# Sharing out the node blocks of a graph network between its edge passes: other shares, and a GpSimd add with one wait less

## The chip, the cores and the metric

The kernel runs on one core of a Trainium2 chip. The metric is the device time of one execution in microseconds (us). Engines are named PE (TensorE), DVE (VectorE), ACT (ScalarE), POOL (GpSimd) and SP (SyncE, which here only issues DMAs).

## What is computed

Four graph layers follow each other on 100000 nodes of 128 features with 25000 edges, sorted by destination, each with a residual and a layer norm:

```
x = layernorm(x + L0(x, edge attributes))     # x + softplus-MLP of the summed edge attributes
x = layernorm(x + L1(x, edge weights))        # self and weighted-neighbour products, halved
x = layernorm(x + L2(x))                      # relu(x @ w_s + sum over edges of (x @ w_n)[src])
x = layernorm(x + L3(x))                      # two Chebyshev layers of order 3, relu between
```

Most nodes have no incoming edge. For these every layer is a plain product with weights.

## The kernel before

The work has two kinds. *Node blocks*: 196 blocks of 512 nodes go through all four layers as if they had no edge, and are written to the output. *Edge passes*: the rows of nodes with edges are computed apart, pass after pass, and scattered over the output at the end.

Each engine has a program of its own, written by hand, and runs through the same stretches in the same order: a setup, tgt0, src0, "nodes" (node blocks alone), then six merged passes L1, L2, T1, T2, LH and LA, and LB, the last scatter. `leave` and `enter` make every engine wait at each border for all five. An edge pass works on quads of four tiles, 49 turns (QUADS) and a tail of 2 to 4 (TAIL). In each turn POOL gathers rows with four indirect DMAs, three turns ahead (LEAD) into a ring of four buffers; ACT weights them (not in L2), PE turns them into PSUM, DVE sums them by a scan, and products follow.

A node block's turn is cut in three parts (PARTS), and `node_part(q)` issues part q % 3 of turn q // 3 - 1 on each engine, for blocks at different depth at once. On PE and DVE the parts are:

- part 0: PE p2 (L1563, bank 4), the x3 turn (L1510), p1 (L1563); DVE statistics of y3 (L933), u2 (L1017, from p2), y1 (L1025, from p1);
- part 1: PE h (L1630, four matmuls in two halves) and the y0 turn (L1510); DVE statistics of u2 and y0 (bn0, L933), tmpv (L1044);
- part 2: PE the y1 turn (L1510) and p3 (L1652); DVE off3 (L1059), x3 (L1065) and y3 (L1072, from p3). ACT copies what PE turned into yTa, yTb and yTc (L1237).

POOL makes y0 (L630: x and a constant row added, 128x512, both in SBUF) for the block two ahead. In the stretch alone this is done in part 2, and it waits for y3 of block g - 2, the last DVE work of that part; in the merged passes it is done in part 1, without that wait. Elsewhere in the stretch alone POOL makes 352 table look-ups by indirect DMA (L660, LOOKS_ALONE), dealt over the parts; the other 40 are dealt over L1 and L2.

Of the 603 parts, PARTS x ALONE = 261 are issued alone. Each merged pass takes SEAM_PARTS before its `enter` (the seam, while POOL's first gathers run) and SHARE[p] inside, dealt evenly over its turns. `Plan` lays these out; the numbers are such that nearly every merged turn has one part:

```
    def after(self, p, g):
        return [self.first[p] + q for q in dealt(SHARE[p], g.c, QUADS + TAIL[p])]
```

In merged turns ("shared") node parts use other PSUM banks than alone: y0, y1 and x3 are all turned into bank 0, p2 and p3 share bank 4, p1 and the second half of h share bank 6. PE so waits for y0T_kept ahead of the y1 turn, for y1_made ahead of h's second half, and for y3_made ahead of p2. A turn of a pass first issues its edge work, then its parts. T1 ends its edge work with a turn of agg into bank 7, which ACT copies to oe (lap_kept) before the next turn's xe can be turned there; T2 ends with the product that DVE adds to oe (L1183, near_kept).

Of the kernel before, what the change touches and what calls it, by code (L numbers as in the profile page):

```python
# [22 lines left out]
BLOCKS = -(-NODES // 512)  # L23
# [2 lines left out]
BINS = -(-NODES // P)  # L26
EPS = 1e-5
RING = 4
ALONE = 87
PARTS = 3  # L30
NODE_PARTS = PARTS * (BLOCKS + 5)
MERGED = ("L1", "L2", "T1", "T2", "LH", "LA")
TAIL = {"L1": 4, "L2": 4, "T1": 2, "T2": 3, "LH": 2, "LA": 4}
SEAM_PARTS = 5
SHARE = {"L1": 53, "L2": 53, "T1": 51, "T2": 52, "LH": 51, "LA": 52}
LEAD = 3
LOOKS_ALONE = 352
LOOKS_LATER = 2 * TILES - LOOKS_ALONE
assert TILES == 4 * QUADS and QUADS % 2 == 1 and LOOKS_ALONE >= TILES
assert PARTS * ALONE + sum(SHARE.values()) + SEAM_PARTS * len(MERGED) == NODE_PARTS  # L40


def dealt(total, turn, turns):
    return range(total * turn // turns, total * (turn + 1) // turns)


class Plan:


    def __init__(self):  # L50
        self.seam, self.first, at = {}, {}, PARTS * ALONE
        for p in MERGED:
            self.seam[p] = range(at, at + SEAM_PARTS)
            at += SEAM_PARTS
            self.first[p] = at
            at += SHARE[p]

    def after(self, p, g):
        return [self.first[p] + q for q in dealt(SHARE[p], g.c, QUADS + TAIL[p])]

# [67 lines left out]
def gnn_kernel(nc, x, src, dst, attr, ew, W1, b1, W2, b2, Wself, bself, Wneigh, bneigh, ws, wn, G1, gb1, G2, gb2, out):  # L128
    ctx = ExitStack()
    with ctx:  # L130
# [103 lines left out]
        def signal(name, per):  # L234
            per = per if isinstance(per, dict) else {p: 1 for p in per.split()}
            return Signal(sem(name), per, turns)

        def transfer(name, at_once=2, **n):
# [25 lines left out]
        y3_made, bn3, mv3, rs3, off3_made = (  # L264
            signal(n, "nodes") for n in ("y3_made", "bn3", "mv3", "rs3", "off3_made"))
# [48 lines left out]
        def leave(eng):  # L314
            eng.drain().then_inc(seam, 1)
# [45 lines left out]
        def _(sp):  # L361
# [98 lines left out]
            def x_load(g):  # L460
                if g.inside(BLOCKS):
                    y0_made.wait(sp, "nodes", g, back=RING)
                    sp.dma_start(xin[:, g.r], block_of(x, g)).then_inc(x_in.of(g), 16)

            def node_part(q):
                g, part = Turn(q // PARTS - 1), q % PARTS
                g4 = g.less(4)
                if part == 0:
                    x_load(g.less(-4))
                if part == 1 and g4.inside(BLOCKS):  # L470
                    final_made.wait(sp, "nodes", g4)
                    if g4.c == BLOCKS - 1:
                        out_st.wait(sp, "nodes", g4, back=1)
                    sp.dma_start(block_of(out, g4), outb[:, g4.b]).then_inc(out_st.of(g4), 16)

            enter(sp, "nodes")
            for c in range(3):
                x_load(Turn(c))
            for q in range(PARTS * ALONE):
                node_part(q)  # L480
# [76 lines left out]
        def _(pool):  # L557
# [64 lines left out]
            def make_y0(p, g):  # L622

                (x_in if p == "nodes" else x_gathered).wait(pool, p, g)
                y0_turned.wait(pool, p, g, back=2)
                bn0.wait(pool, p, g, back=2)
                if p == "src0":
                    x1_most.wait(pool, p, g, back=2)
                    x1_made.wait(pool, p, g, back=2)
                gp.tensor_tensor(y0[:, g.b], xin[:, g.r if p == "nodes" else g.b], all4(c0h[:, :]), ALU.add)\  # L630
                    .then_inc(y0_made.sem, 1)
# [26 lines left out]
            def look(at):  # L658
                for j, c in ((n // TILES, n % TILES) for n in at):
                    gp.indirect_dma_start(out=looked[:, c, 2 * j:2 * j + 2], out_offset=None, in_=node_table,  # L660
                                          in_offset=bass.IndirectOffsetOnAxis(ap=look_idx[:, c, j:j + 1], axis=0))\
                        .then_inc(look_in[j], 16)

            def node_part(q):
                g, part = Turn(q // PARTS - 1), q % PARTS
                alone = q < PARTS * ALONE
                if part == (2 if alone else 1) and g.less(-2).inside(BLOCKS):
                    if alone and g.less(2).inside(BLOCKS):
                        y3_made.wait(pool, "nodes", g.less(2))
                    make_y0("nodes", g.less(-2))  # L670

            enter(pool, "nodes")
            make_y0("nodes", Turn(0))
            for q in range(PARTS * ALONE):
                node_part(q)
                look(dealt(LOOKS_ALONE, q, PARTS * ALONE))
            leave(pool)

            def merged_pass(p, table_, index, width=P):
                def rows_of(g):  # L680
                    if g.inside(QUADS):
                        gather(p, g, table_, index, rows, g.r, width, rows_in, [(summed, RING)])

                enter(pool, p)
                for c in range(LEAD):
                    rows_of(Turn(c))
                    node_part(PLAN.seam[p][c])
                for q in PLAN.seam[p][LEAD:]:
                    node_part(q)
                for c in range(QUADS + TAIL[p]):  # L690
                    rows_of(Turn(c + LEAD))
                    if p in ("L1", "L2"):
                        half = LOOKS_LATER // 2
                        look([LOOKS_ALONE + (half if p == "L2" else 0) + n for n in dealt(half, c, QUADS + TAIL[p])])
                    for q in PLAN.after(p, Turn(c)):
                        node_part(q)
                leave(pool)
# [11 lines left out]
            for c in range(QUADS):  # L709
                g = Turn(c)  # L710
# [1098 lines left out]
```

## Time and profile before

| | |
|---|---|
| median of 3 runs | 3871.53 us (3871.31 to 3874.39) |
| the profiled execution | 3871.31 us |
| its span, first to last instruction | 3869.5 us |
| busy, share of the span | PE 82%, DVE 80%, ACT 68%, POOL 66% |
| chain that ended last | PE 49%, DVE 18%, POOL 13%, issue 10%, DMA 4%, ACT 4% |
| mean granted TensorE clock | 0.937 of full speed |

The stretches are, in us from the start of the span: nodes alone 926.1 to 1545.3, L1 to 1882.2, L2 to 2198.3, T1 to 2564.7, T2 to 2970.0, LH to 3320.5, LA to 3604.4, LB to the end. In the rows below times are in us unless marked ns. A row of the timeline gives start, length, engine, line, operation, out<-in, shape and count (x4: four like it, merged), and in brackets the idle time of the engine ahead of it and what ended it.

### The profile page before, as it was taken

The page shows a single profiled execution, that of the slowest core. Times are in us where ns is not written, and L with a number is a line of the kernel's source. Part 1 is how long each engine was busy: PE and PEld are TensorE (multiplying, and loading weights), DVE is VectorE, ACT ScalarE, POOL GpSimd, SP SyncE. Part 2 cuts the span into 40 slices and gives each one's busy share as a digit, 9 for nine tenths or more (in the row PEclk, how much of TensorE's full clock was granted, in tenths as well). Part 3 has the DMA queues.
Part 4 walks back from the last instruction along what each step waited for, and adds up shares of the span by engine and source line. Part 5 has one row for each costly group of instructions (what it writes and reads, how often), then busy time and mean ns, then how long its engine had stood idle before and what let it go on. Part 6 is the DMA issues. An engine that isn't in the chain of part 4 may idle for free.

```text
span 3869.5 us, 74505 instructions
## 1 busy us (share of the span) xinstructions
PE 3155.1 (82%) x20774; PEld 2500.3 (65%) x20774; DVE 3097.5 (80%) x12882; ACT 2643.2 (68%) x7801; POOL 2572.0 (66%) x2650
## 2 busy tenths in 40 slices
PE   5778867777999999999888899989998999767000
PEld 2345546665888887777787666667777999656000
DVE  8969979997999999899899855568777888899100
ACT  0047769997888888899777777767776666699100
POOL 6757778884777776777477665645553666577576
PEclk9979989998999999999999999999999999998555
DMA  1056636564222222455355466657776776455332
GB/s 26 1 151 187 186 98 213 213 213 150 78 73 78 78 78 73 145 159 161 119 168 163 134 220 216 215 176 261 266 266 203 233 223 223 141 178 167 110 97 79
DMA packets 326131, 601.52 MB, mean 155 GB/s; under 512 B 71214, under 2 KB 99687, under 8 KB 325722
## 3 DMA queue, kind: packets, MB, share of 16 engines
q1 hardware_dynamic: 249434, 469.25, 36.0%
q0 software_dynamic: 76288, 127.51, 12.0%
q8 instruction: 172, 2.82, 0.3%
q14 instruction: 237, 1.94, 0.2%
HBM read 314.08 MB, written 283.99 MB: 155 GB/s over the span
## 4 chain that ended last, share of the span: by engine, by line
PE 49%; DVE 18%; POOL 13%; issue 10%; DMA 4%; ACT 4%; POOLq 0%; SPq 0%; DVEq 0%; ACTq 0%
PE ps L1563 8%; PE ps L1652 7%; PE ps L1510 7%; PE ps L1630 7%; PE ps L1709 4%; POOL node_put L582 3%; POOL rows L594 3%; POOL xin L594 3%; PE ps L1744 3%; POOL out_dram L713 2%; DVE bn L933 2%; PE ps L1725 2%; PE ps L1724 2%; PE ps L1669 2%; DVE agg L1118 2%
## 5 line engine op out<-in xcount | busy, mean ns | idle before, releaser
L594 POOL DMA_INDIRECT rows<-state,rows_of_src x588 | 557.5, 948 | 276.6 <-issue 156.4
L594 POOL DMA_INDIRECT rows<-lap,rows_of_lap x392 | 371.6, 948 | 258.6 <-issue 103.2
L660 POOL DMA_INDIRECT looked<-node_table,look_idx x392 | 372.2, 950 | 113.0 <-issue 103.5
L630 POOL TENSOR_TENSOR y<-xin,c0h 128x512 f32<-128x512 f32 x245 | 313.7, 1281 | 164.1 <-DVE y L1072 64.0
L1118 DVE TENSOR_TENSOR_SCAN agg<-same,agg,ps 128x512 f32<-128x512 uint8 x288 | 366.1, 1271 | 55.8 <-PE ps L1669 50.5
L1652 PE MATMUL ps<-V,hT 128*128 128x128 f32 x3136 | 401.4, 283 | 1.6 <-ACT hT L1345 1.6
L1630 PE MATMUL ps<-yTc,G02c 128*128 128x512 f32 x784 | 384.0, 609 | 20.2 <-DVE y L1025 15.2
L933 DVE BATCH_NORM_STATS2 bn<-y 128x6 f32<-128x128 f32 x1764 | 374.2, 274 | 24.6 <-POOL y L630 24.6
L1652 PEld LDWEIGHTS ps<-V,hT 128*128 128x128 f32 x3136 | 376.7, 197 | 13.7 <-ACT hT L1345 2.1
L1510 PEld LDWEIGHTS ps<-ident,y 128*128 128x128 f32 x1960 | 237.5, 144 | 194.7 <-issue 171.6
L1563 PE MATMUL ps<-ws_sb,yTb 128*128 128x128 f32 x1960 | 279.6, 287 | 82.0 <-DVE y L1072 78.7
L1510 PE MATMUL ps<-ident,y 128*128 128x128 f32 x1960 | 282.2, 279 | 78.6 <-POOL y L630 42.0
L1337 ACT ACTIVATE outb<-y,off,rs 128x128 f32<-128x128 f32 x784 | 320.6, 482 | 0.0
L1563 PEld LDWEIGHTS ps<-ws_sb,yTb 128*128 128x128 f32 x1960 | 246.6, 197 | 96.4 <-issue 86.4
L1345 ACT ACTIVATE hT<-ps,gb1c_col 128x512 f32<-128x512 f32 x392 | 259.7, 683 | 69.2 <-PE ps L1630 62.2
L1563 PE MATMUL ps<-A,yTa 128*128 128x128 f32 x1960 | 277.2, 287 | 34.6 <-ACT yTa L1237 34.6
L1375 ACT ACTIVATE rows<-rows,lap_w 128x128 f32<-128x128 f32 (+1 forms) x784 | 270.5, 424 | 37.2 <-DMA rows<-lap,rows_of_lap 29.7
L1318 ACT ACTIVATE unused<-y 128x128 bf16<-128x128 f32 x980 | 287.9, 300 | 0.0
L1563 PEld LDWEIGHTS ps<-A,yTa 128*128 128x128 f32 x1960 | 251.4, 201 | 46.3 <-ACT yTa L1237 46.2
L594 POOL DMA_INDIRECT rows<-state_h,rows_of_src x196 | 185.9, 949 | 137.0 <-PE ps L1671 57.7
L594 POOL DMA_INDIRECT xin<-in_x_dram,dst_g x196 | 199.0, 1015 | 95.0 <-issue 47.5
L1237 ACT ACTIVATE yTc<-ps 128x512 f32<-128x512 f32 x245 | 144.9, 591 | 160.2 <-PE ps L1510 159.8
(286 smaller groups left out, 8951.6 us busy)
## 6 DMA issues: line engine op xcount, KB each, us to landing
state_h<-hb SPq DMA_DIRECT2D x98, 512.0 KB, 5.8
xin<-in_x_dram SPq DMA_DIRECT2D x196, 256.0 KB
out_dram<-outb SPq DMA_DIRECT2D x196, 256.0 KB
xe<-state SPq DMA_DIRECT2D x196, 256.0 KB
state<-outb SPq DMA_DIRECT2D x98, 256.0 KB
state<-oe SPq DMA_DIRECT2D x98, 256.0 KB
h_pre<-hb SPq DMA_DIRECT2D x49, 512.0 KB, 3.3
rows<-in_edge_attr_10x_dram SPq DMA_DIRECT2D x48, 320.0 KB
```

The source lines that it names most:

```text
L594: gp.indirect_dma_start(out=dest[:, at, k, 0:width], out_offset=None, in_=table_, in_offset=bass.IndirectOffsetOnAxis(ap=index[:, c:c + 1] ...
L630: gp.tensor_tensor(y0[:, g.b], xin[:, g.r if p == "nodes" else g.b], all4(c0h[:, :]), ALU.add)\
L660: gp.indirect_dma_start(out=looked[:, c, 2 * j:2 * j + 2], out_offset=None, in_=node_table, in_offset=bass.IndirectOffsetOnAxis(ap=look_id ...
L933: i = v.bn_stats(bn[:, n, k, :], y[:, k, :])
L1118: v.tensor_tensor_scan(t[:, g.b].rearrange("p k d -> p (k d)"), same[:, 512 * g.c:512 * g.c + 512], ps[:, bk, :], t[:, 1 - g.b, 3, P - 1:P ...
L1318: i = a.activation(unused[:, k, :], y1[:, g.b, k, :], ACT.Square, accum_out=ssum[:, g.b, k:k + 1])
L1337: i = a.activation(outb[:, g4.b, k, :], y3[:, g4.b, k, :], ACT.Identity, bias=off3[:, g4.b, k:k + 1], scale=rs[:, 3, g4.b, k:k + 1])
L1375: i = a.activation(rows[:, g.r, k, 0:width], rows[:, g.r, k, 0:width], ACT.Copy, scale=weight[:, c:c + 1])
L1510: i = t.transpose(bank(bk)[:, k, :], source[:, k, :], ident[:, :])
L1563: i = t.matmul(bank(bk)[:, k, :], lhs[:, k, :], w[:, :], start=True, stop=True)
L1630: t.matmul(ps[:, 5 + j, :], G02c[:, j * P:(j + 1) * P], yTc[:].rearrange("p k d -> p (k d)"), start=True, stop=True).then_inc(h_made.sem, 1)
L1652: i = t.matmul(bank(4 if shared else 7)[:, k, :], hT[:, j, k, :], V02[:, j, :], start=j == 0, stop=j == 1)
```

## The change

Six turns of node blocks fewer are done alone (ALONE 87 to 81), a seam has four parts and not five, and the 24 parts that this frees are put into the passes' shares, which are no longer even. 30 look-ups move from the stretch alone to L1 and L2. POOL makes y0 in part 1 everywhere, and no longer waits for y3 in the stretch alone.

```diff
-ALONE = 87
+ALONE = 81
-SEAM_PARTS = 5
-SHARE = {"L1": 53, "L2": 53, "T1": 51, "T2": 52, "LH": 51, "LA": 52}
+SEAM_PARTS = 4
+SHARE = {"L1": 66, "L2": 70, "T1": 44, "T2": 38, "LH": 48, "LA": 70}
-LOOKS_ALONE = 352
+LOOKS_ALONE = 322
 LOOKS_LATER = 2 * TILES - LOOKS_ALONE
...
             def node_part(q):
                 g, part = Turn(q // PARTS - 1), q % PARTS
-                alone = q < PARTS * ALONE
-                if part == (2 if alone else 1) and g.less(-2).inside(BLOCKS):
-                    if alone and g.less(2).inside(BLOCKS):
-                        y3_made.wait(pool, "nodes", g.less(2))
+                if part == 1 and g.less(-2).inside(BLOCKS):
                     make_y0("nodes", g.less(-2))
```

## Rows read from the trace of the kernel before

**Rows 1.** Busy time by stretch: from:to, length; engines' busy time (instructions); clock, DMA.

```profile
926.10:1545.30 619.20, 600.11 (x4098) 493.98 (x4098) 603.81 (x3337) 523.82 (x1702) 447.06 (x440) 0.99 0.26 76
1545.30:1882.20 336.90, 326.54 (x2187) 258.61 (x2187) 307.04 (x1431) 288.73 (x918) 229.28 (x235) 0.97 0.46 144
1882.20:2198.30 316.10, 274.02 (x2114) 248.84 (x2114) 309.92 (x1352) 233.79 (x689) 230.46 (x236) 0.97 0.51 157
2198.30:2564.70 366.40, 357.74 (x1867) 241.38 (x1867) 194.14 (x774) 276.99 (x758) 208.92 (x214) 1.00 0.60 202
2564.70:2970.00 405.30, 376.91 (x2482) 294.45 (x2481) 314.47 (x938) 281.36 (x723) 209.94 (x215) 1.00 0.72 248
2970.00:3320.50 350.50, 343.40 (x2850) 323.30 (x2851) 284.26 (x878) 223.31 (x620) 210.47 (x215) 1.00 0.67 213
3320.50:3604.40 283.90, 192.78 (x1164) 159.60 (x1164) 265.00 (x1212) 244.10 (x765) 202.71 (x209) 0.86 0.53 164
```

**Rows 2.** The page, costliest groups: busy us, mean ns, idle before it.

```profile
L660 POOL DMA_INDIRECT looked<-node_table,look_idx x392 | 372.2, 950 | 113.0 <-issue 103.5
```

**Rows 3.** Timeline, one turn of the stretch alone, DVE and POOL.

```profile
1200.05 0.68 DVE L1072 TENSOR_TENSOR y<-ps,x 128x512 f32<-128x512 f32 x1
...
1200.81 1.27 POOL L630 TENSOR_TENSOR y<-xin,c0h 128x512 f32<-128x512 f32 x1 [0.84 <-DVE y L1072]
...
1205.25 0.14 DVE L1044 SCALAR_TENSOR_TENSOR tmpv<-ssum,mv 128x4 f32<-128x4 f32 x1
...
1205.85 0.15 DVE L1059 SCALAR_TENSOR_TENSOR off<-mv,rs 128x4 f32<-128x4 f32 x1
...
1207.02 0.68 DVE L1072 TENSOR_TENSOR y<-ps,x 128x512 f32<-128x512 f32 x1
```

**Rows 4.** L2: off3 beside a y0 in the timeline, and off3's group.

```profile
1945.38 1.78 DVE L1059 SCALAR_TENSOR_TENSOR off<-mv,rs 128x4 f32<-128x4 f32 x1
1945.84 1.29 POOL L630 TENSOR_TENSOR y<-xin,c0h 128x512 f32<-128x512 f32 x1
...
L1059 DVE SCALAR_TENSOR_TENSOR off<-mv,rs 128x4 f32<-128x4 f32 x19 | 18.7, 983 | 0.0
```

**Rows 5.** Timeline, end of L1: a y0 that had waited for bn0.

```profile
1858.00 0.15 DVE L1044 SCALAR_TENSOR_TENSOR tmpv<-ssum,mv 128x4 f32<-128x4 f32 x1
...
1858.25 1.27 POOL L630 TENSOR_TENSOR y<-xin,c0h 128x512 f32<-128x512 f32 x1 [15.95 <-DVE bn L933]
```

**Rows 6.** Timeline of PE, seam of LA: p2 of two blocks, three parts apart.

```profile
3320.52 1.13 PE L1563 MATMUL ps<-ws_sb,yTb 128*128 128x128 f32 x8 [0.87 <-DVE y L1072]
...
3330.12 1.13 PE L1563 MATMUL ps<-ws_sb,yTb 128*128 128x128 f32 x8 [0.87 <-DVE y L1072]
```

**Rows 7.** Timeline, three turns of L1 from part 0's p2 on.

```profile
1699.96 1.06 PE L1563 MATMUL ps<-ws_sb,yTb 128*128 128x128 f32 x8
...
1702.18 0.60 PE L1510 MATMUL ps<-ident,xe 128*128 128x128 f32 x4
...
1704.66 1.12 DVE L1025 SCALAR_TENSOR_TENSOR y<-ps,rs,b1c 128x128 f32<-128x128 f32 x4
...
1709.09 0.60 ACT L1237 ACTIVATE yTa<-ps 128x512 f32<-128x512 f32 x1
...
1712.15 0.60 PE L1510 MATMUL ps<-ident,y 128*128 128x128 f32 x4
...
1717.02 0.68 DVE L1072 TENSOR_TENSOR y<-ps,x 128x512 f32<-128x512 f32 x1
```

**Rows 8.** Timeline: part 1 and ACT's copy in T1, part 0 and DVE's add in T2.

```profile
2384.12 1.88 PE L1630 MATMUL ps<-yTc,G02c 128*128 128x512 f32 x4
2385.04 0.60 ACT L1237 ACTIVATE oe<-ps 128x512 f32<-128x512 f32 x1
...
2789.08 1.06 PE L1563 MATMUL ps<-ws_sb,yTb 128*128 128x128 f32 x8
2789.28 0.69 DVE L1183 TENSOR_TENSOR oe<-ps,xe 128x512 f32<-128x512 f32 x1 [0.15 <-PE ps L1744]
```

## The prediction

> **What bounds the kernel now.** I read the page first, then the busy times stretch by stretch, then the timeline inside one turn of each stretch, because the change moves pieces of one piece of work (the node blocks) between stretches and every stretch has its own limit. The table of stretches [rows 1] is to be read for the engine that has no room: in the stretch alone DVE is busy 603.8 of 619.2 us and PE 600.1; in L1 it is PE (326.5 of 336.9), in L2 DVE (309.9 of 316.1), in T1 PE (357.7 of 366.4), in T2 PE (376.9 of 405.3), in LH PE (343.4 of 350.5), in LA DVE (265.0 of 283.9). No stretch has much slack, so moving a part saves about what it costs elsewhere, unless it creates or removes a wait. So the waits decide, and three views show them: the alone turn [rows 3], the pace of parts that stand next to each other without edge work between [rows 6], and one turn of L1, T1 and T2 [rows 7, 8].
>
> **Part by part.** Positions follow from the plan's arithmetic. Per pass the parts (seam and shared) go L1 58 to 70, L2 58 to 74, T1 56 to 48, T2 57 to 42, LH 56 to 52, LA 57 to 74: 18 more in all, for six turns fewer alone. Before, every merged turn holds one part (one turn of LA none). Afterwards 13 turns of L1 and 17 each of L2 and LA hold two, and 7 of T1, 14 of T2 and 3 of LH none.
>
> *Six alone turns fewer.* A turn lasts from one y3 add to the next, 1207.02 - 1200.05 = 6.97 us [rows 3]: -41.8 us.
>
> *y0 unpaced.* Now POOL's y0 add waits for y3 of the turn (it starts 0.08 us after that add ends, idle 0.84 us before [rows 3]). It then overlaps only DVE work that it does not disturb. After the change it waits only for y0_turned and bn0 of two blocks earlier. POOL's own work in an alone turn is 322 x 3/243 = 3.98 look-ups and a y0: with (372.2 + 113.0)/392 = 1.24 us each, idle time included [rows 2], and 1.27 for y0 that makes 6.2 us, under 6.97. So POOL runs ahead until bn0 stops it, nearly a turn earlier than now, and y0 starts when bn0 is there. The trace has this release: y0 at 1858.25, ended by DVE's bn, 0.25 us after tmpv (L1044) began, tmpv itself ending on time [rows 5]. In the alone turn tmpv starts at 1205.25, so y0 would run from 1205.50 to 1206.77. The next DVE instruction with two SBUF inputs is off3 (L1059), now at 1205.85. What then happens is in L2: off3 beside a y0 took 1.78 us instead of 0.15 and ended at 1947.16, 0.03 after y0 [rows 4]. So off3 ends at 1206.80 instead of 1206.00, x3, y3 and the turn's limiting engine are 0.8 us late, each turn. Nothing hides that: DVE follows itself without a gap. POOL needs a few turns to catch up; I take 78 of 81 turns: +62.4 us. Bounds: 0 (never in phase), and 1.4 us a turn if tmpv is held too, since in [rows 4] an instruction that had begun 0.46 us before y0 was held: tmpv would end at 1206.80 and off3 0.61 us after it, as now (1206.00 against 1205.39 [rows 3]). The order in [rows 5] is for 0.8.
> By the Trainium skill (SBUF — State Buffer, Who interferes with whom) a DVE instruction with two SBUF inputs contends with a GpSimd instruction that reads SBUF, and whichever issues first keeps the shared pair of ports for its whole length. By that rule off3 is held and tmpv, issued first, never is, so the sum is as above; the L2 row differs from it, since there the earlier one waited, and it is why the costlier case keeps a chance.
>
> *L1, +13 shared parts, -1 seam part.* PE turns follow at (1712.15 - 1699.96)/2 = 6.1 us (so part 1 between these two began near 1706.06), and a part takes PE 1702.18 - 1699.96 = 2.2 us [rows 7]: 13 x 2.2 = 28.6. The second part of a turn must also wait for what the first one's DVE or ACT work delivers, and in L1 these run behind because they first finish the edge work. Part 1 after 0: the second half of h needs y1, ready at 1704.66 + 1.12 = 1705.78, 5.8 us after part 0 began; PE is there after 2.2 + 0.9 (half of h's 1.88 [rows 8]): 2.7 us lost, 4 times. Part 2 after 1: bank 0 is free when yTa is copied, 1709.69, 3.6 us after part 1 began, PE there at 2.2: 1.4, 4 times. Part 0 after 2: p2 needs y3, 1717.70, 5.5 after part 2 began, PE there at 2.2: 3.3, 4 times, and once in the last turn, without edge work, 0.9 [rows 6]. Together 30.5 us. Bounds: the parts alone (0), or these. I take 30.5, because PE is the engine that would have to absorb it. A seam part costs 9.60/3 = 3.2 us [rows 6], but the seam covers the first gathers, so dropping one gives 0 to 3.2; I take 1.6 in each pass. L1: 28.6 + 30.5 - 1.6 = +57.5.
>
> *L2, +17, -1.* DVE per part is 603.8/261 = 2.31 us [rows 1]: 39.3. A pair costs DVE between 0 and the seam's extra of (9.60 - 6.97)/3 = 0.88: 0 to 15, I take 7. The look-ups moved here (15 in L1, 15 in L2, 1.24 us each) lie on POOL, which in L2 is busy 230.5 us plus 0.3 after each of 236, some 300 of 316; 15 look-ups and 6 y0 add 26, less than DVE's, so they are free as long as DVE adds more. L2 has y0 collisions already: its 19 off3 take 983 ns on average, 19 x 0.83 = 15.8 us more than at 0.15 [rows 4]. They may vanish (-16) or go on. L2: +45.
>
> *LA, +18, -1.* 18 x 2.31 = 41.6, pairs 7, seam -1.6; DVE idles 18.9 us now, most of it at the ends; I let it absorb 6 (bounds 0 and 18.9): +41.
>
> *T1, -7, -1.* A turn without a part does not save 2.2: the next xe turn needs bank 7, which ACT frees at 2385.04 + 0.60 = 2385.64, 1.5 us after PE would be ready at 2384.12 [rows 8]. 7 x 0.7 + 1.6 = -6.5 (bound -18). *T2, -14, -1.* The same with DVE's near_out add: 2789.97 against 2789.08, 0.9 exposed: 14 x 1.3 + 1.6 = -19.8 (bound -34). *LH, -3, -1.* 3 x 2.2 + 1.6 = -8.2.
>
> *SP* issues the same transfers; x loads wait for a y0 that now comes earlier. Setup, tgt0, src0 and LB are untouched: 0.
>
> **Sum**: -41.8 + 62.4 + 57.5 + 45 + 41 - 6.5 - 19.8 - 8.2 = +129.6. The profiled execution took 3871.31 us, 1.8 outside its span of 3869.5, within 0.3 of the median of 3871.53. So 3871.3 + 129.6 = 4001 us.
>
> **Rivals.**
> (a) y0 never meets off3 in the alone stretch: +67, 3938 us. For it: POOL may settle in another phase, as it is slower than DVE for the first turns. Against: only waits, not its speed, can hold it back. It decides if L1059 stays at 0.15 us there.
> (b) The second part of a turn costs no wait, because the engines drift apart: -30.5 - 7 - 7, 3956 us. Against: L1's turns are so regular that the lag returns every turn.
> (c) tmpv is held too: 78 x 0.6 = +47, 4048 us.
> (d) The other side: the parts added to L1, L2 and LA ride free, since these passes are paced by POOL's gathers (196 at 1.24 us make 243 of LA's 283.9). Then 48 shared parts cost nothing, and the sum is -41.8 + 62.4 - 34.5 = -14, 3857 us. The point from which it decides is a cost under 0.3 us a part, against 2.2 and 2.31 in the rows. DVE's 265.0 of 283.9 in LA and PE's 326.5 of 336.9 in L1 speak against it.
>
> **How the numbers follow.** Forecast 0.62, (a) 0.12, (b) 0.12, (c) 0.08, (d) 0.06. The forecast's own range is 3970 to 4030, from the bounds of L2's collisions, LA's idle time and the seams. To leave out no more than 2 in 10 the range goes down over (a) and (b) to 3930 and up to 4040. A change of 0.2% (7.7 us) is about what can be told from none here. Only (d) is faster or the same: faster 0.04, same 0.02, slower 0.94.
>
> **What would show it.** The alone stretch at about 640 us instead of 619, with 81 turns of about 7.8 us; y0 in it released by bn and not by y3; L1059 there near 0.9 us. L1 near 394 us, its two-part turns 9.7 to 11.6 us; L2 near 361, LA near 325; T1 near 360, T2 near 385, LH near 342. If the alone turn stays at 6.97 us, or if two-part turns of L1 take 8.3, the forecast is wrong by those terms.

## The result, and the profile after

The changed kernel took 4047.32 us (median of 4 runs, 4041.50 to 4048.19) against 3871.42 us of the kernel before (4 runs, 3869.16 to 3874.39): ratio 1.045, 95% interval 1.0433 to 1.0469. The prediction said slower and 4001 us, in 3930 to 4040: the direction is right, the size is 46 us short, and the time lies 7 us above the range. The profiled execution of the changed kernel took 4037.99 us (span 4036.2), so the step-by-step account below explains 37 of the 46 us; the rest is the spread between executions of the same kernel. Of all executions reported here one is left out, of the kernel of experiment 4: it took 5602.01 us at a mean granted clock of 0.551, where the others have 0.93 to 0.94.

The busy times of the changed kernel by stretch, the answer to [rows 1] in the same columns (stretch alone, L1, L2, T1, T2, LH, LA):

```profile
914.20:1546.70 632.50, 576.92 (x3810) 464.48 (x3810) 618.13 (x3095) 486.83 (x1582) 411.28 (x404) 0.98 0.24 69
1546.70:1959.60 412.90, 366.50 (x2379) 290.79 (x2379) 345.11 (x1593) 314.51 (x998) 247.97 (x254) 0.95 0.40 124
1959.60:2324.50 364.90, 314.08 (x2377) 281.60 (x2376) 330.91 (x1559) 266.89 (x795) 251.76 (x256) 0.96 0.46 143
2324.50:2687.00 362.50, 344.32 (x1726) 228.62 (x1726) 175.66 (x673) 261.60 (x708) 205.78 (x212) 0.98 0.60 201
2687.00:3076.60 389.60, 349.12 (x2240) 268.94 (x2240) 279.98 (x742) 251.28 (x623) 203.25 (x210) 0.99 0.74 251
3076.60:3423.30 346.70, 337.61 (x2799) 318.06 (x2799) 274.19 (x820) 215.03 (x590) 207.57 (x213) 0.99 0.67 213
3423.30:3771.30 348.00, 233.71 (x1431) 194.87 (x1430) 313.70 (x1436) 277.71 (x880) 210.11 (x215) 0.87 0.46 143
```

| stretch | before, us | after, us | measured | forecast |
|---|---|---|---|---|
| alone | 619.2 | 632.5 | +13.3 | +20.6 |
| L1 | 336.9 | 412.9 | +76.0 | +57.5 |
| L2 | 316.1 | 364.9 | +48.8 | +45 |
| T1 | 366.4 | 362.5 | -3.9 | -6.5 |
| T2 | 405.3 | 389.6 | -15.7 | -19.8 |
| LH | 350.5 | 346.7 | -3.8 | -8.2 |
| LA | 283.9 | 348.0 | +64.1 | +41 |

The rows sum to +178.8 (in the stretch alone, six turns fewer gave back 43.7 us and y0's pace cost 57.0, see experiment 2). The stretches whose code did not change (the setup, tgt0, src0, LB) came out 12 us shorter in this execution. So +166.7 in the profile, against +129.6 forecast. L1 and LA together are 41.6 us over their forecast: that is the miss.

**The stretch alone.** The timeline of one turn of the changed kernel, DVE first, then POOL (start, duration, engine; lines past 667 are 3 lower than before, so off3 is L1056, tmpv L1041 and y3 L1069):

```profile
958.27 0.95 DVE L1056 SCALAR_TENSOR_TENSOR off<-mv,rs 128x4 f32<-128x4 f32 x1
...
965.40 0.15 DVE L1041 SCALAR_TENSOR_TENSOR tmpv<-ssum,mv 128x4 f32<-128x4 f32 x1
...
966.00 0.95 DVE L1056 SCALAR_TENSOR_TENSOR off<-mv,rs 128x4 f32<-128x4 f32 x1
...
965.65 1.28 POOL L630 TENSOR_TENSOR y<-xin,c0h 128x512 f32<-128x512 f32 x1 [1.60 <-DVE bn L930]
```

This is the forecast's mechanism: y0 starts 0.25 us after tmpv, as in [rows 5], and 0.10 us after tmpv has ended, released by bn and no longer by y3 [rows 3]. off3, issued 0.35 us after y0, takes 0.95 us instead of 0.15 and ends with it. The turn is 966.00 - 958.27 = 7.73 us (6.97 in [rows 3]).

**A turn of L1 with parts 2 and 0.** Timeline of POOL, DVE and PE, and below it the windows around it (columns as above; the eighth figure is PE's granted clock):

```profile
1776.98 1.27 POOL L630 TENSOR_TENSOR y<-xin,c0h 128x512 f32<-128x512 f32 x1
...
1777.09 1.19 DVE L1056 SCALAR_TENSOR_TENSOR off<-mv,rs 128x4 f32<-128x4 f32 x1
...
1780.08 2.04 PE L1560 MATMUL ps<-ws_sb,yTb 128*128 128x128 f32 x8 [4.33 <-DVE y L1069]
...
1782.77 1.92 PE L1560 MATMUL ps<-A,yTa 128*128 128x128 f32 x8
```

```profile
1764.00:1769.90 5.90, 5.90 (x35) 3.97 (x34) 5.81 (x24) 5.39 (x16) 4.80 (x6) 1.00 0.50 167
1776.00:1780.00 4.00, 0.00 (x0) 0.00 (x0) 3.96 (x20) 1.53 (x10) 2.21 (x2) 0.88 0.30 98
1780.00:1785.30 5.30, 5.22 (x24) 5.25 (x25) 2.05 (x8) 2.29 (x6) 0.00 (x0) 0.50 0.00 0
```

Two things stand here that the forecast did not price. PE waits 4.33 us for y3 where 3.3 were forecast, and off3, held by a y0, lost 1.04 us on the way. And when y3 is there, PE works at a granted clock of 0.50, the 1.2 GHz level: the eight products take 2.04 us where [rows 6, 7] have 1.13 and 1.06. The turn took 15.4 us where 11.6 were forecast: 2.6 for 5.22 us of work at half clock and 1.0 for off3 make 15.2. By the Trainium skill (TensorE: Matmul & The Clock Gate, HAM oscillation — how this bites in real kernels) a matmul kernel whose bursts of work are parted by waits for DMAs starts every burst at the lower clock. The trace agrees for this wait, which is for DVE: 0.50 behind it, 1.00 in the turn ahead of it. It does not for every wait: in L2 of the same execution the same products followed three waits of 3.52 to 3.57 us at a granted clock of 1.00. One of them:

```profile
2122.14 1.13 PE L1560 MATMUL ps<-ws_sb,yTb 128*128 128x128 f32 x8 [3.57 <-DVE y L1069]
```

The waits of PE in L1 after (engine, name, line, releaser; total us, times, longest):

```profile
PE ps L1560 <- DVE y L1069: 23.2, 11, 4.3
PE ps L1627 <- DVE y L1022: 13.6, 5, 3.8
```

### The profile page after: what moved, and what is told of

It is laid out like the page before. It is cut to its first block, busy times and chain, and to the rows that moved or that the text cites. A ratio compares the mean times of both kernels' runs of the same rounds, so it can differ in the third digit from the quotient of the medians.

```text
span 4036.2 us, 74433 instructions
## 1 busy us (share of the span) xinstructions
PE 3197.0 (79%) x20774; PEld 2522.5 (62%) x20774; DVE 3155.6 (78%) x12882; ACT 2645.0 (66%) x7801; POOL 2564.8 (64%) x2650
## 3 DMA queue, kind: packets, MB, share of 16 engines
q0 software_dynamic: 76288, 127.51, 11.4%
## 4 chain that ended last, share of the span: by engine, by line
PE 47%; DVE 23%; issue 10%; POOL 9%; ACT 5%; DMA 5%; SPq 0%; POOLq 0%; DVEq 0%; ACTq 0%
PE ps L1560 8%; PE ps L1507 7%; PE ps L1649 6%; PE ps L1627 6%; PE ps L1706 4%; POOL node_put L582 3%; DVE bn L930 3%; PE ps L1741 3%; PE ps L1721 2%; PE ps L1722 2%; DVE agg L1115 2%; DVE bnm L1142 2%; DMA oe<-last_out 2%; PE ps L1666 2%; POOL xin L594 2%
## 5 line engine op out<-in xcount | busy, mean ns | idle before, releaser
L1560 PE MATMUL ps<-ws_sb,yTb 128*128 128x128 f32 x1960 | 289.9, 294 | 124.2 <-DVE y L1069 119.8
L1649 PEld LDWEIGHTS ps<-V,hT 128*128 128x128 f32 x3136 | 373.5, 195 | 15.7 <-ACT hT L1342 4.7
L1560 PEld LDWEIGHTS ps<-ws_sb,yTb 128*128 128x128 f32 x1960 | 255.1, 203 | 141.6 <-issue 128.3
L1560 PEld LDWEIGHTS ps<-A,yTa 128*128 128x128 f32 x1960 | 258.6, 206 | 46.4 <-ACT yTa L1234 46.3
L1022 DVE SCALAR_TENSOR_TENSOR y<-ps,rs,b1c 128x128 f32<-128x128 f32 x784 | 219.9, 343 | 52.3 <-PE ps L1560 47.3
```

The source lines that it names most:

```text
L1560: i = t.matmul(bank(bk)[:, k, :], lhs[:, k, :], w[:, :], start=True, stop=True)
L1649: i = t.matmul(bank(4 if shared else 7)[:, k, :], hT[:, j, k, :], V02[:, j, :], start=j == 0, stop=j == 1)
```

## The experiments

Each ran against the kernel before on the same chip (medians of it 3869.9 to 3872.4 us). Stretch lengths are those of the profiled executions.

**1 and 2. The change in its two halves.** First the kernel before with POOL's edit alone:

```diff
-                alone = q < PARTS * ALONE
-                if part == (2 if alone else 1) and g.less(-2).inside(BLOCKS):
-                    if alone and g.less(2).inside(BLOCKS):
-                        y3_made.wait(pool, "nodes", g.less(2))
+                if part == 1 and g.less(-2).inside(BLOCKS):
                     make_y0("nodes", g.less(-2))
```

> The kernel before with one part of the change: POOL makes y0 in part 1 everywhere and does not wait for y3 in the stretch alone (87 turns). Theory (off3 has to wait for the end of y0, 0.76 us a turn as in the trace after): some 82 turns x 0.76 = +62 us, 3934 us, alone stretch about 680 us, turns of 7.7 us. Rival (the longer alone turn after the change comes from something else, say from the look-ups dealt otherwise): 3871 us.

Then the changed kernel with exactly this undone:

> The changed kernel with only the POOL edit undone: y0 in part 2 and after y3 in the stretch alone, the new shares kept. Theory: 4047 less 75 turns x 0.76 = 57, so 3990 us; the shares alone are then worth +119. Rival (the two parts of the change work on each other, y0's earlier place also makes the merged passes longer): below 3975 us.

Measured: 3930.04 us (3923.22 to 3935.90), ratio 1.0153 (1.0136 to 1.0171), and 3986.84 us (3980.63 to 3989.34), ratio 1.0296 (1.0278 to 1.0313). The stretch alone of each, and off3's group in it in the changed kernel (instructions; busy us, mean ns):

```profile
922.90:1597.86 674.96, 617.39 (x4098) 496.86 (x4098) 663.36 (x3329) 523.83 (x1702) 446.51 (x440) 0.99 0.24 69
```

```profile
925.64:1501.14 575.50, 561.75 (x3810) 462.12 (x3810) 560.97 (x3095) 486.82 (x1582) 409.94 (x404) 0.98 0.27 76
1501.14:1913.33 412.19, 364.10 (x2379) 288.71 (x2379) 345.23 (x1593) 314.11 (x998) 248.06 (x254) 0.95 0.40 123
```

```profile
L1056 DVE SCALAR_TENSOR_TENSOR off<-mv,rs 128x4 f32<-128x4 f32 x77 | 69.9, 908 | 0.0
...
L1041 DVE SCALAR_TENSOR_TENSOR tmpv<-ssum,mv 128x4 f32<-128x4 f32 x79 | 12.2, 155 | 0.0
```

So y0's pace is worth 675.0 - 619.2 = 55.8 us before and 632.5 - 575.5 = 57.0 after. The two halves add up: L1 is 412.9 us with it and 412.2 without, and the two runs' +59.9 and +116.7 us make 176.6 where the whole change cost 175.9. tmpv at 155 ns is not held, but for one of its 79 (0.81 us), which started 0.50 us after a y0.

**3 and 4. L1's pairs, and the clock by itself.** The kernel before with 12 parts moved from the stretch alone to L1, and the same with work for PE in the waits:

```diff
-ALONE = 87
+ALONE = 83
-SHARE = {"L1": 53, ...
+SHARE = {"L1": 65, ...
```

> The kernel before with 12 parts moved from the stretch alone to L1 (ALONE 83, L1's share 65, all else as before): 12 of L1's turns get two parts, 3 of the kind 0 and 1, 4 of 1 and 2, 5 of 2 and 0 (one of them in the last turn). Alone: -4 x 6.97 = -27.9. Theory of the prediction (only waits: 2.7, 1.4 and 3.3 us lost): L1 +26.4 + 27.8 = +54, total +26, 3898 us, two-part turns of 11.0, 9.7 and 11.6 us. Theory formed on the trace after (a wait of PE over some 2.5 us is followed by a stretch at half clock, which costs 1.6 us more for 0 and 1 and 2.5 to 3 more for 2 and 0): total +43, 3914 us, two-part turns of 12.6, 10.0 and 14.5 us.

```diff
+            def busy(n, turn_):
+                if turn_ is not None and turn_.inside(QUADS):
+                    turned_kept.wait(pe, "L1", turn_)
+                    for k in range(n):
+                        t.transpose(bank(TURNED)[:, k % 4, :], ident[:, :], ident[:, :])
...
+                    busy(28, turn_)
+                    busy(22, turn_)
+                    busy(11, turn_)
```

> As the kernel with 12 parts more in L1, but PE does not idle where a second part waits: it issues 22, 11 or 28 transposes of the identity into bank 7 there (0 and 1, 1 and 2, 2 and 0), work whose result nobody reads, about as long as the wait. If the half clock after the wait is a cost of its own: two-part turns fall to about 11.0, 10.0 and 12 us with the granted clock near 1.0 in them, and the time is 10 to 15 us under that of the kernel without the transposes. If the waits are all there is: the same time or some us more.

Measured: 3911.58 us (3907.49 to 3913.47), ratio 1.0104 (1.0087 to 1.0120); with fillers three executions took 3894.93 (the profiled one), 3900.30 and 3909.76 us, ratio 1.0089 (1.0068 to 1.0109). The intervals of the two ratios overlap, so the gain is not shown by the total time; it is read from L1 in the two profiles, first without and then with fillers:

```profile
1513.31:1920.46 407.15, 367.65 (x2379) 290.74 (x2379) 338.36 (x1586) 314.21 (x998) 233.94 (x239) 0.95 0.40 124
```

```profile
1514.44:1908.27 393.83, 377.98 (x2601) 303.57 (x2601) 338.22 (x1586) 313.83 (x998) 233.97 (x239) 0.98 0.41 129
```

Adding 222 transposes made L1 13.3 us shorter. The turns (1,2) are 10.0 to 10.2 us in both; those of the other two kinds went from 12.2 to 15.4 down to 11.3 to 12.9, close to the 11.0 and 11.6 of the forecast. In these turns the granted clock no longer falls, and L1's is 0.98 instead of 0.95. The half clock is a cost of its own, and it is most of what L1's forecast lacked: in experiment 3 L1 grew by 70.3 us where the prediction's terms gave 54, and the fillers took 13.3 of these 16 back.

**5. Only the cheap kind of pair in L1.** As 3, but the plan puts the 12 second parts where they make a turn (1,2):

```diff
+        if p == "L1":
+            spots = [q for q in range(SHARE[p] - 1) if (self.first[p] + q) % PARTS == 1]
+            chosen = {spots[i] for i in dealt_places(SHARE[p] - QUADS - TAIL[p], len(spots))}
...
+            return groups[g.c]
```

> L1 takes 65 parts as in the run e3 (L1 407.2 us, total 3911.6), but its 12 two-part turns are all of the kind (1,2). By the changed kernel's trace a turn (1,2) takes 10.0 us, one of (0,1) 12.6 and one of (2,0) 14.7, against 6.1 for a turn with one part. If the kind of the pair, by the wait between its two parts and the half clock behind it, is what prices it, L1 is 336.9 + 12 x 3.9 = 384 and the total 3888. If a second part costs the same wherever it stands, L1 stays near 407 and the total near 3911.

Measured: 3884.04 us (3879.51 to 3892.32), ratio 1.0038 (1.0026 to 1.0051):

```profile
1510.20:1890.31 380.11, 351.67 (x2379) 277.44 (x2379) 336.96 (x1586) 314.19 (x998) 233.92 (x239) 0.99 0.44 133
```

27 us less in L1 with the same parts: the two-part turns took 9.5 to 10.2 us and the granted clock is 0.99 where it was 0.95.

**6 and 7. The same for LA.** 12 parts moved to LA, then with fillers in LA's second parts:

> The kernel before, with 12 parts moved out of the stretch alone into LA (ALONE 83, LA 64), so that 11 of LA's turns take two parts: (0,1) and (2,0) five times each, (1,2) once. The stretch alone loses 26.4 us, as it did when 12 parts went to L1. By the terms of the prediction (2.3 us a part in LA, waits included) LA goes from 284 to about 311 and the total to about 3872. By the changed kernel's own LA (64.0 us for 18 parts, 3.6 each) LA goes to about 327 and the total to about 3887. If LA's excess over the forecast is owed to (0,1) and (2,0), of which nearly all pairs here are, it is 330 or more and the total 3890 or more.

> The kernel of the run beside it (LA 64 parts), with transposes of the identity into a bank that LA does not use, put where TensorE waits for the second part of a turn: 28, 22 or 11 of them by the part. They add work and remove none. If the half clock that follows those waits is what LA's pairs cost beyond the waits, LA comes out about 10 to 14 us shorter than in the run beside it, as L1 did by 13.4 us. If LA's excess comes from VectorE held by GpSimd's y0, or from the waits alone, LA is the same or some us longer, as the fillers delay the sums of the next turn.

(SHARE LA 64 and ALONE 83; the fillers as in 4, into a bank that LA leaves free.) Measured: 3889.39 us (3883.00 to 3891.47), ratio 1.0045 (1.0029 to 1.0062), LA 331.8; and 3891.58 us (3888.33 to 3892.86), ratio 1.0057 (1.0041 to 1.0074), LA 336.6. DVE's own waits in LA, without and with fillers:

```profile
DVE y L1025 <- PE ps L1563: 6.9, 5, 1.9
DVE u L1017 <- PE ps L1563: 5.9, 6, 1.3
...
DVE agg L1118 <- PE ps L1669: 3.3, 2, 2.3
```

```profile
DVE agg L1118 <- PE ps L1677: 12.4, 8, 2.5
...
DVE y L1025 <- PE ps L1563: 4.4, 5, 1.7
DVE u L1017 <- PE ps L1563: 2.6, 6, 0.8
```

The waits for the products fell by 5.8 us, and those for the next turn's sums (agg) rose by 9.1: the fillers stood in the way. LA became 4.8 us longer, the outcome that was set down beforehand against the clock; since the fillers also delayed the next turn, that run does not decide. One turn (2,0) of the first, in the timeline, shows both suspects at once (DVE and POOL, then PE):

```profile
3488.43 1.89 DVE L1065 SCALAR_TENSOR_TENSOR x<-u,rs,gb_row 128x128 f32<-128x128 f32 x1
...
3488.89 1.27 POOL L630 TENSOR_TENSOR y<-xin,c0h 128x512 f32<-128x512 f32 x1
...
3493.15 0.69 DVE L1017 SCALAR_TENSOR_TENSOR u<-ps,y 128x512 f32<-128x512 f32 x1 [1.32 <-PE ps L1563]
3495.57 1.13 DVE L1025 SCALAR_TENSOR_TENSOR y<-ps,rs,b1c 128x128 f32<-128x128 f32 x4 [1.73 <-PE ps L1563]
...
3491.07 2.05 PE L1563 MATMUL ps<-ws_sb,yTb 128*128 128x128 f32 x8 [5.82 <-DVE y L1072]
```

x3's last instruction of four is held to the end of a y0 (1.89 us, 0.35 by itself), PE has by then waited 5.82 us, its products come at half clock, and DVE, LA's limiting engine, waits for them twice.

**8. Fillers ahead of part 0 alone.** 40 transposes, in LA's turns with two parts:

> The kernel of the run e5 (LA 64 parts, LA 331.8 us), with 40 transposes of the identity put on TensorE ahead of part 0 alone, in the turns of LA with two parts. There TensorE waits 4.0 to 6.8 us for y3 and the products then come at half clock, while VectorE waits 1.3 us for the first and up to 1.9 for the second. The fillers take about 40 x 0.11 = 4.4 us, so they end before y3 is there and delay nothing. If the half clock is what makes VectorE wait, its waits for L1563 (12.8 us in e5) go to about 3 and LA to about 320, the total to about 3880. If they are owed to the order of the parts alone, LA stays within 3 us of 331.8 and the total near 3890.

Measured: 3881.83 us (3878.70 to 3885.87), ratio 1.0031 (1.0020 to 1.0041). PE in the timeline, LA's window, DVE's waits:

```profile
3482.33 4.53 PE L1603 MATMUL ps<-ident 128*128 128x128 f32 x40
3487.01 1.13 PE L1563 MATMUL ps<-ws_sb,yTb 128*128 128x128 f32 x8
```

```profile
3292.52:3614.54 322.02, 248.11 (x1756) 211.57 (x1756) 299.77 (x1368) 267.04 (x845) 208.32 (x213) 0.95 0.49 151
```

```profile
DVE y L1025 <- PE ps L1563: 3.5, 5, 0.7
DVE u L1017 <- PE ps L1563: 2.4, 6, 0.5
```

LA is 9.7 us shorter with 400 transposes more: 6.9 from the two waits, 3.2 from DVE's busy time (303.0 to 299.8; x3 is held four times instead of six). So what the clock gave back is about the 6.9.

**9. Only the cheap kind of pair in LA.** As 6, planned as in 5:

> LA takes 64 parts as in the run e5 (LA 331.8 us: of its growth of 47.8 us, 27.9 are the parts at 2.32 us of VectorE, about 10 are x3 held by GpSimd's y0, and 10 are VectorE's idle time), but its two-part turns are all of the kind (1,2). If the excess is owed to the turns (0,1) and (2,0), in which TensorE waits up to 6.8 us and VectorE then waits for products at half clock, the idle time goes back to about 19 us and LA to 312 to 322 us, the total to 3871 to 3881. If a second part costs the same wherever it stands, LA stays near 332 and the total near 3890.

Measured: 3875.22 us (3864.94 to 3881.52), ratio 1.0010 (1.0000 to 1.0019). LA is 11.6 us shorter. The window of LA and x3's group in it, first with the ordinary pairs of experiment 6, then with these:

```profile
3292.88:3624.64 331.76, 220.78 (x1356) 181.44 (x1356) 302.99 (x1368) 267.42 (x845) 207.88 (x213) 0.88 0.48 147
...
L1065 DVE SCALAR_TENSOR_TENSOR x<-u,rs,gb_row 128x128 f32<-128x128 f32 x80 | 33.1, 475 | 0.0
```

```profile
3292.97:3613.15 320.18, 222.59 (x1356) 181.90 (x1356) 290.79 (x1368) 270.31 (x845) 208.40 (x213) 0.88 0.49 152
...
L1080 DVE SCALAR_TENSOR_TENSOR x<-u,rs,gb_row 128x128 f32<-128x128 f32 x80 | 22.8, 347 | 0.0
```

Ten of the 11.6 us are x3 no longer held. The idle time, which was to go back to 19, stayed at 320.2 - 290.8 = 29.4 us, and LA's granted clock at 0.88: that half of the expectation was wrong. What these pairs gained in LA is that y0 met x3 no more, which the plan did not aim at.

**10. The whole change with cheap pairs.** The changed kernel, all second parts of L1, L2 and LA in turns (1,2):

> The changed kernel with nothing else altered than where the second parts of L1, L2 and LA stand: all two-part turns of the three passes are of the kind (1,2). L1 by the measured 10.0 us of such a turn: 336.9 + 13 x 3.9 = 388, 25 less than the changed kernel's 412.9; LA 10 to 20 less than 348; L2 up to 8 less than 365. Together 4047 - 25 - 15 - 5 = about 4002 us, which is near the forecast of the prediction. If the kind of pair does not matter, 4047.

Measured: 3988.44 us (3985.16 to 3991.51), ratio to the kernel before 1.0310 (1.0293 to 1.0327); 59 us under the changed kernel. L1, L2 and LA:

```profile
1554.49:1939.28 384.79, 354.18 (x2379) 279.41 (x2379) 340.04 (x1593) 314.64 (x998) 248.67 (x254) 0.98 0.43 133
1939.28:2290.23 350.95, 309.77 (x2377) 276.86 (x2376) 337.43 (x1559) 267.80 (x795) 251.87 (x256) 0.98 0.48 149
3384.07:3718.09 334.02, 232.01 (x1431) 190.88 (x1430) 303.49 (x1436) 280.14 (x880) 210.84 (x215) 0.89 0.49 149
```

-28.1, -14.0 and -14.0 us, with not one instruction more or less. That is 14 us better than expected. The three gains differ in kind. In L1 and L2 PE waits less and its clock is higher (in L2 DVE's idle time falls from 34.0 to 13.5 us). In LA 10.2 of the 14.0 us are DVE's busy time: off3 and x3 were held there six times and are not held now.

**11 to 13. The look-ups.** The change moved 30 look-ups out of the stretch alone. Three kernels moved them the other way, all else as before:

> The kernel before, with all 40 later look-ups issued in L1 and none in L2. GpSimd's work in L2 at the moment is 236 instructions in 316 us. If GpSimd sets L2's pace together with the tensor_tensor y0 (19 of them, some holding VectorE), L2 falls by 10 to 20 us and L1 grows by 0 to 8: total 3853 to 3870. If L2 is paced by VectorE, busy for 310 of 316 us, nothing moves by more than 3 us in L2 and L1 grows by up to 8: total 3871 to 3880.

> The kernel before, with 30 of the 40 later look-ups in L1 and 10 in L2. With 40 and 0 L2 fell by 16.1 us and L1 grew by 6.2. GpSimd's L2 with 10 look-ups is about 300 + 10 x 1.24 - 20 x 1.24 = 288 us, under the 300 that L2 took, so if GpSimd's count alone decides, L2 stays near 300 and L1 grows by 3 only: total 3858. If every look-up in L2 costs by shifting y0 onto VectorE's instructions, L2 is near 308 and the total 3865.

```diff
-LOOKS_ALONE = 352
+LOOKS_ALONE = 372
...
-                        look([LOOKS_ALONE + (half if p == "L2" else 0) + n for n in dealt(half, ...)])
+                        if p == "L1":
+                            look([LOOKS_ALONE + n for n in dealt(LOOKS_LATER, ...)])
```

> The kernel before, with 20 look-ups more in the stretch alone (372), 20 in L1 as before and none in L2. GpSimd's work in an alone turn becomes 372/87 = 4.28 look-ups of 1.24 us and a y0 of 1.27: 6.6 us, under the turn's 6.97. If that room is real, the stretch alone stays at 619, L1 at 337, L2 goes to 300: total 3855. If turns with five look-ups (7.5 us of GpSimd) make y0 late, so that it meets off3 or x3, each such turn costs up to 0.8 us: 26 turns, 20 us, total about 3875.

Measured: 3862.16 us (3854.36 to 3870.03), ratio 0.9977 (0.9965 to 0.9989); 3861.23 us (3853.34 to 3871.59), ratio 0.9979 (0.9970 to 0.9989); and 3853.06 us (3850.44 to 3858.63), ratio 0.9959 (0.9945 to 0.9973), the fastest kernel of the study. In the first L1 took 343.1 us and L2 300.1. In the last L1 took 333.1 us, and the stretch alone and L2 have these windows:

```profile
922.40:1542.70 620.30, 601.58 (x4099) 494.70 (x4100) 605.31 (x3347) 523.50 (x1702) 466.35 (x460) 0.98 0.26 76
...
1875.79:2175.41 299.62, 267.46 (x2115) 242.47 (x2114) 292.99 (x1352) 234.12 (x689) 212.52 (x216) 0.99 0.54 165
```

and in L2 the instructions that a y0 can hold, of this kernel and of the one with 30 and 10 look-ups:

```profile
L1162 DVE SCALAR_TENSOR_TENSOR offm<-mvm,rsm 128x4 f32<-128x4 f32 x49 | 14.1, 287 | 0.0
L1059 DVE SCALAR_TENSOR_TENSOR off<-mv,rs 128x4 f32<-128x4 f32 x19 | 3.0, 160 | 0.0
```

```profile
L1162 DVE SCALAR_TENSOR_TENSOR offm<-mvm,rsm 128x4 f32<-128x4 f32 x49 | 22.7, 464 | 0.0
```

L2 loses 16.5 us, 16.9 of them DVE's busy time (309.9 to 293.0), and off3's 18.7 us [rows 4] are 3.0. So it is not POOL's amount of work that L2 gets back but the moment at which y0 runs: in all four kernels L2 is DVE's busy time and 6.2 to 7.4 us. The stretch alone, with 20 look-ups more, stayed at 620.3 us. With 10 look-ups left in L2 the y0 meets offm more often (22.7 us), and L2 is 309.6, as the second theory of that run had it.

## Why the prediction was wrong, by its own steps

- **What bounds each stretch**: right for the sums. Parts cost close to what the rows said wherever only they were counted: 12 parts fewer alone saved 26.4 us (4 turns at 6.6), a part in L1 costs PE (351.7 - 326.5)/12 = 2.1 us, a part in LA costs DVE (290.8 - 265.0)/12 = 2.15, where 6.97 us a turn, 2.2 and 2.31 us were taken.
- **y0 unpaced, +62.4**: mechanism right, size near. 55.8 and 57.0 measured; the turn grew by 0.76 and not 0.8, and some turns at both ends kept off3 at 0.15. By the Trainium skill (SBUF — State Buffer, Who interferes with whom), whichever of the two engines issues first keeps the shared ports. In the stretch alone the trace agrees: off3, 0.35 us behind y0, is held to its end, and tmpv, 0.25 us ahead, is not; but tmpv is over 0.10 us before y0 starts, so it is no test of the rule. In the merged passes the recorded starts do not agree with it: in LA an x3 that starts 0.46 us before y0 was held, as in [rows 4], and in L2 after a tmpv that starts 0.32 us before y0 took 1.63 us. Who starts first in the trace does not tell who is held.
- **L1, +57.5 against +76.0: the failed step.** It is the term "Together 30.5 us", whose bounds were "the parts alone (0), or these", so that nothing above it was allowed. PE's busy time grew by 366.5 - 326.5 = 40.0 us where 28.6 were counted: 11.4 more. The same 2379 instructions keep PE busy 351.7 us in experiment 5, at a clock of 0.99, so 14.8 us of the 40.0 are work at half clock behind the waits, a cost that the sum did not have. PE's idle time grew by 36.0 (10.4 to 46.4) where 30.5 - 1.6 were counted: 7.1 more, about what off3 lost by being held in seven turns of L1 (7.5 us). For (1,2) the forecast was 9.7 and the turn 10.0.
- **LA, +41 against +64.1: the second failed step**, with two terms. "Pairs 7" and "I let it absorb 6" (of DVE's idle time) had the wrong sign together: DVE's idle grew from 18.9 to 34.3 us, 14.5 of it the two waits for PE's products (16.5 us against 2.0), in part because they come at half clock (experiment 8, in a kernel with 12 parts more in LA); their rows in LA after are these:

```profile
DVE y L1022 <- PE ps L1560: 9.5, 6, 1.9
DVE u L1014 <- PE ps L1560: 7.0, 6, 1.3
```

 And DVE's busy time grew by 48.7 where 41.6 were counted, off3 and x3 being held by y0 six times (10.1 us). What was not absorbed but added makes 15.4 + 7.1 against -0.6: the miss of 23.
- **L2, +45 against +48.8**: near, by luck, since two errors cancel. The collisions did vanish (off3 158 ns on average in L2 after, 15.8 us gained), which the forecast kept as a bound and did not count. But DVE's idle grew from 6.2 to 34.0 us, four times the 7 for pairs.
- **T1, T2 and LH**: -23.4 against -34.5. T2's step stands in the waits of PE, 13 empty turns that wait 0.9 us each for DVE's add, as forecast from [rows 8]:

```profile
PE ps L1733 <- DVE oe L1180: 11.4, 13, 0.9
```

 Inside a pass an empty turn saved 0.5 (T1, 6.4 us instead of 6.9 to 7.0) and 1.2 us (T2, 6.4 instead of 7.6) where 0.7 and 1.3 were taken. The larger part of the miss stands at the start of the three passes. Each now begins with an empty turn behind a seam that is one part shorter, and that gave nothing: from the border to the end of the second turn (in T2 of the third) it is 28.7, 38.4 and 27.9 us before, 29.0, 39.2 and 27.6 after. The sum had 1.6 us for each seam and 0.7, 1.3 and 2.2 for these turns, 9.0 of the 11 us.
- **The rivals.** (a), (b) and (d) are out: off3 at 908 ns, two-part turns of 10 to 15.4 us in L1, LA longer by its parts. (c) had 4048 us, the measured time, by a mechanism that did not happen: tmpv is at 155 ns. A total that fits is no evidence for its story; the row named beforehand decides.

What stays open: how LA's 15.4 us of idle time divide between half clock and the order of the parts, since with 12 parts more and cheap pairs 10 us more than before stayed in place. Open too is what lets PE keep its clock behind one wait of 3.5 us and lose it behind another of 2.5.

## What to carry to other kernels

A second piece of work in a turn costs its own time only if what it needs is there; price each kind of pair from what the first piece's other engines deliver, and put the pairs where the wait is shortest (59 us here, for a change of order alone, some 10 of them because y0 fell elsewhere). A bound taken from the waits is a lower bound wherever PE is idle for some microseconds, because the work behind the wait may run at half clock, as it did behind most of the long waits in L1. And a small instruction of DVE with two SBUF inputs can take the whole of a GpSimd tensor_tensor's length: when POOL's pace changes, list what it will run beside, in every stretch.

## What the hardware showed that was not expected

- PE's granted clock was 0.50 in the 5.3 us behind a wait of 4.33 us for another engine, in a kernel whose mean is 0.93, and 1.00 behind one of 3.57 us in the next pass; 222 useless transposes in L1 gained 13.3 us and 400 in LA 9.7.
- In the trace of the changed kernel 82 of the off3, offm and tmpv start inside a y0, up to 0.75 us after it did, and every one ends with that y0 or up to 0.16 us later. Twelve more (x3, off3, offm, tmpv) start 0.18 to 0.65 us ahead of a y0 and are held in the same way.
- The same 19 y0 in L2 cost DVE 15.8 us or nothing on off3, by whether POOL issues 20 look-ups between the gathers; with 10 the cost moved to another instruction (offm 222 to 464 ns). Moving work off an engine that was not full gained 16.5 us in L2.
